# Twelve linear-attention layers: s in two equal halves, f32 for the first, f32r for the second, one batch in f32

**Profiler page.** How to read it: one execution, slowest core, us unless ns; L and a number is a source line. 1 busy time by engine, 2 the same in 40 slices (tenths; PEclk the granted TensorE clock), 3 DMA queues, 4 the chain that set the end, 5 groups by cost and what they waited for, 6 DMA issues and landing times.

```text
span 308.2 us, 9599 instructions
## 1 busy us (share of the span) xinstructions
PE 302.1 (98%) x4010; PEld 283.8 (92%) x4010; DVE 216.9 (70%) x651; ACT 192.0 (62%) x459; POOL 133.8 (43%) x142
## 2 busy tenths in 40 slices
PE   8999999999999999999999999999999999999994
PEld 8989999899998998989989999899998889999983
DVE  0477586676876768758677587676765997888874
ACT  3458667686585675865758668577586276444451
POOL 3064180480723806418045072360634663655533
PEclk9999999999999999999999999999999999999999
DMA  7603003030030210300203002020000000121112
GB/s 265 265 2 113 6 6 109 4 113 2 2 115 3 74 43 4 113 4 10 105 5 113 2 3 79 4 75 6 5 0 2 2 2 0 37 64 41 34 35 72
DMA packets 8908, 14.96 MB, mean 49 GB/s; under 512 B 800, under 2 KB 5280, under 8 KB 8864
## 3 DMA queue, kind: packets, MB, share of 16 engines
q1 hardware_dynamic: 8144, 13.34, 13.1%
q10 hardware_dynamic: 720, 0.99, 0.9%
HBM read 12.23 MB, written 2.10 MB: 46 GB/s over the span
## 4 chain that ended last, share of the span: by engine, by line
PE 96%; DMA 1%; DVE 1%; POOLq 0%; issue 0%; POOL 0%; ACT 0%; SPq 0%
PE ps L988 14%; PE ps L1097 14%; PE ps L1063 13%; PE ps L1218 7%; PE ps L946 6%; PE ps L945 6%; PE ps L944 6%; PE ps L1027 4%; PE ps L1007 4%; PE ps L1206 4%; PE ps L1207 4%; PE ps L1178 2%; PE ps L1038 2%; PE ps L961 2%; PE ps L1014 2%; PE ps L999 2%
## 5 line engine op out<-in xcount | busy, mean ns | idle before, releaser
L428 POOL TENSOR_TENSOR wq_lo<-w,wq_hi 128x512 fp32r<-128x512 f32 x12 | 15.3, 1279 | 112.7 <-ACT wq_hi L551 112.7
L466 POOL TENSOR_TENSOR step_lo<-step,step_hi 128x512 fp32r<-128x512 f32 (+1 forms) x44 | 48.9, 1144 | 13.4 <-ACT step_hi L574 13.4
L944 PE MATMUL ps<-state_hi,step_hi 128*128 128x258 f32 x154 | 44.4, 288 | 0.0
L946 PE MATMUL ps<-state_hi,step_lo 128*128 128x258 f32 x154 | 43.6, 283 | 0.0
L945 PE MATMUL ps<-state_lo,step_hi 128*128 128x258 f32 x154 | 43.5, 282 | 0.0
L988 PE MATMUL ps<-w,gram 128*128 128x128 f32 x352 | 42.8, 275 | 0.0
L988 PEld LDWEIGHTS ps<-w,gram 128*128 128x128 f32 x352 | 41.9, 192 | 0.6
L547 ACT COPY gk<-ps 128x512 f32<-128x512 f32 x48 | 28.1, 586 | 21.3 <-PE ps L988 21.3
L1097 PE MATMUL ps<-step,gram 128*128 128x128 f32 x320 | 40.6, 281 | 0.0
L574 ACT CAST step_hi<-step 128x512 fp32r<-128x512 f32 (+1 forms) x44 | 24.7, 566 | 24.7 <-DVE step L764 24.7
L1097 PEld LDWEIGHTS ps<-step,gram 128*128 128x128 f32 x320 | 37.3, 192 | 1.3
(11 more groups left out here) (148 smaller groups left out, 671.2 us busy)
## 6 DMA issues: line engine op xcount, KB each, us to landing
w<-weights SPq DMA_DIRECT2D x12, 592.5 KB, 3.8
xchan<-x_chan SPq DMA_DIRECT2D x8, 256.0 KB, 4.0
out<-xchan SPq DMA_DIRECT2D x7, 256.0 KB, 2.3
xt<-x_tok SPq DMA_DIRECT2D x4, 258.0 KB, 5.5
xt<-x_tok ACTq DMA_DIRECT2D x3, 258.0 KB, 5.3
fw_int<-ffn_weights SPq DMA_DIRECT2D x1, 576.0 KB, 5.0
cst<-consts SPq DMA_DIRECT2D x1, 147.5 KB, 6.9
xt<-x_tok SPq DMA_DIRECT2D x1, 129.0 KB, 2.6
```

The costliest lines, as they stand in the source:

```text
L466: nc.gpsimd.tensor_tensor(step_part(step_lo, g, True), step_part(step, g, True), step_part(step_hi_f, g, True), ALU.subtract).then_inc(ste ...
L944: nc.tensor.matmul(dst, l_hi, r_hi, start=True, stop=False)
L946: return nc.tensor.matmul(dst, l_lo, r_hi, start=False, stop=True)
```

**Old kernel.**

| what | value |
|---|---|
| median of three runs | 310.81 us |
| span of the profiled execution | 308.2 us |
| TensorE busy, share of the span | 302.1 us, 98% |
| VectorE, ScalarE, GpSimd busy | 216.9, 192.0, 133.8 us |
| idle time of TensorE that was put down to a wait (three waits, all in or ahead of the first layer) | 1.5 us |
| share of TensorE in the chain that ended last | 96% |
| from the start of the two B products to the start of N (158.02 to 158.66) | 0.64 us |
| from the start of the shift product to that of the next H product (143.84 to 143.98) | 0.14 us |

**Computes.**

```python
for i in range(12):
    q, k, v = split(x @ Wqkv[i].T + bqkv[i])          # 16 heads of 8
    att = einsum('bhqd,bhkd->bhqk', q, k) * scale     # no softmax
    y = einsum('bhqk,bhkd->bhqd', att, v)
    x = y @ Wproj[i].T + bproj[i] + x
x = layernorm(x0 + x)
x = layernorm(x + (silu(x @ wg.T) * (x @ wu.T)) @ wd.T)
```

**Patch.** N's first half is f32 in all four quadrants and its second half f32r, the passes with the low part of s last. N is now one stage with one signal at its end: no step is summed before all of N is done, and the first group is summed in two parts. The B product, of one batch instead of two, and the shift product stand behind N, ahead of H. Batch 14 goes through U in three f32r passes, with its B in them. The low parts of s are made one quadrant at a time, the splitting of s's fourth quadrant on GpSimd is gone, and ScalarE instead of VectorE copies B out. PSUM banks are dealt out anew, and the state's columns are put in another order.

```diff
-WHOLE = 2
+WHOLE = 1
 SPLIT = BATCHES - WHOLE
-SPLIT_PAIRS = PAIRS - 1
+STEPS = GROUPS + 1
+HALF = GROUPS // 2 * P
...
 # TensorE
-                def n_stage(h):
-                    if h == 0:
-                        pe.wait_ge(s_low_half_ready, at(1, 1))
-                        pe.wait_ge(s_high_half_ready, at(1, 1))
-                    else:
-                        pe.wait_ge(s_lo_ready, at(2, 2))
...
+                def n_first():
                     for i in range(QUADS):
+                        if i % 2 == 0:
+                            pe.wait_ge((s_low_half_ready, s_high_half_ready)[i // 2], at(1, 1))
+                        if i == 0:
+                            pe.wait_ge(s_high_half_ready, at(1, 1))
+                        for k in range(QUADS):
+                            r = slice(QUAD * k, QUAD * (k + 1))
+                            nc.tensor.matmul(ps[:, N_BANKS.start + k, 0:HALF], w[r, s, WQ + P * i:WQ + P * (i + 1)], s_rows[r, i, :],
+                                             start=i == 0, stop=i == QUADS - 1)
+                def n_rest():
...
+                    for i in range(QUADS):
+                        if i < QUADS - 1:
+                            pe.wait_ge(s_hi_ready, at(QUADS - 1, i + 1))
+                        else:
+                            pe.wait_ge(s_hi_last_ready, at(1, 1))
+                        one_pass(wq_hi, s_hi, i, first_pass=i == 0)
+                        if i == 0:
+                            pe.wait_ge(wq_lo_ready, at(1, 1))
+                        one_pass(wq_lo, s_hi, i)
+                    for i in range(QUADS):
+                        pe.wait_ge(s_lo_ready, at(QUADS, i + 1))
+                        done = one_pass(wq_hi, s_lo, i, last_pass=i == QUADS - 1)
+                    done.then_inc(n_done, 1)
...
-                s_stage(0)
-                s_stage(1)
+                s_stage((0, 1), S_FIRST, 0)
+                s_stage((2, 3), S_SECOND, GROUPS)
+                if last_layer:
+                    low_parts()
+                n_first()
+                n_rest()
                 if not first:
                     b_whole_stage()
-                if last_layer:
-                    low_parts()
-                n_stage(0)
-                n_stage(1)
+                shift_stage(s, at(1, 1))
...
 # VectorE
+                bq_sums()
+                add_identity(0, range(0, 2))
+                add_identity(0, range(2, GB))
...
+                add_identity(1)
+                take_shift()
+                add_identity(2)
+                add_identity(3)
```

More of the change, by code:

```diff
@@ L71 @@
 CCOLS = C_LOW + 1
-S_H, S_B, S_MU, SCOLS = 0, P, 2 * P, 2 * P + 2
+S_H, S_MU, S_B, SCOLS = 0, P, P + 2, 2 * P + 2
 def build(nc, x_tok, x_chan, weights, ffn_weights, consts, out):
@@ L90, in build @@
         WARM_BANK = 7
-        HALF_BANKS = (slice(0, 4), slice(4, 8))
+        S_FIRST, S_SECOND = slice(0, 4), slice(4, 8)
+        N_BANKS = slice(0, 4)
         GK_BANKS = (2, 3, 0, 1)
-        ROWS_BANK = 6
+        ROWS_BANK = 4
         M_BANKS = (6, 7, 4, 5)
[L96 to L108, removed]
+        H_BANKS = (4, 5, 6, 7)
+        SHIFT_BANK = 7
+        B_WHOLE_BANK = 6
+        PAIR_BANKS = (slice(2, 4), slice(0, 2), slice(4, 6), slice(6, 8))
+        A_BANKS = (4, 5, 3, 2)
+        NUB_FIRST_BANK, NU_ROWS_BANK, NU_PART_BANK = 6, 2, 5
+        NUB_BANKS = (4, 5, 6, 7)
+        Z_FIRST_BANKS = (7, 4)
+        Z_BANK, HT_BANK, DOWN_BANK = 0, 1, 2
+        GATE_BANKS, UP_BANKS = (4, 6, 3), (5, 7, 4)
         cst = sb("cst", [P, CCOLS])
@@ L132, in build @@
         step_hi_f = step_hi[:].bitcast(F32)
[L134 to L138, removed]
+        s_rows = sb("s_rows", [P, QUADS, HALF])
+        s_hi = sb("s_hi", [P, QUADS, HALF], F32R)
+        s_lo = sb("s_lo", [P, QUADS, HALF], F32R)
         wq_hi = sb("wq_hi", [P, QUADS * P], F32R)
@@ L248, in build @@
         s_high_half_ready = sem("s_high_half_ready")
-        s_quad_hi_ready = sem("s_quad_hi_ready")
-        s_quad_lo_ready = sem("s_quad_lo_ready")
         s_hi_ready = sem("s_hi_ready")
+        s_hi_last_ready = sem("s_hi_last_ready")
         s_lo_ready = sem("s_lo_ready")
@@ L320, in b_whole_out, with splits @@
         def b_whole_out(b):
[L321 to L328, removed]
+            return ps[:, B_WHOLE_BANK, P * b:P * (b + 1)]
+        def splits(e):
+            return min(2, SPLIT - 2 * e)
         def split_group(tile, g):
@@ L354, in by_group @@
             return part.rearrange("p (g b) k -> p g k b", b=GB)
[L356 to L360, removed]
         def pair_banks(e):
@@ L387, in _ @@
             for k in range(LAYERS - 2):
-                sp.wait_ge(n_done, 2 * k + 2)
+                sp.wait_ge(n_done, k + 1)
                 sp.wait_ge(shift_ready, k + 1)
@@ L412, in _ @@
             nc.gpsimd.memset(nu_means[:, :], 0.0).then_inc(zeros_set, 1)
-            nc.gpsimd.memset(state_lo_f[:, :, S_B:SCOLS], 0.0).then_inc(b_lo_ready, SPLIT_PAIRS)
+            nc.gpsimd.memset(state_lo_f[:, :, S_MU:SCOLS], 0.0).then_inc(b_lo_ready, PAIRS)
             nc.gpsimd.memset(minus_half[:, :], -0.5).then_inc(o_ready, 1)
@@ L449, in layer @@
                 if last:
-                    pool.wait_ge(b_lo_ready, at(SPLIT_PAIRS, SPLIT_PAIRS))
+                    pool.wait_ge(b_lo_ready, at(PAIRS, PAIRS))
                     pool.wait_ge(kdiag_ready, at(1, 1))
@@ L455, in layer @@
                     bq_products()
-                    split_quad()
                     for g in range(1, GROUPS):
@@ L465, in layer @@
                     pool.wait_ge(step_hi_ready, at(GROUPS, g + 1))
-                    nc.gpsimd.tensor_tensor(step_part(step_lo, g, True), step_part(step, g, True), step_part(step_hi_f, g, True),
+                    nc.gpsimd.tensor_tensor(split_group(step_lo, g), split_group(step, g), split_group(step_hi_f, g),
                                             ALU.subtract).then_inc(step_lo_ready, 1)
@@ L549, in layer @@
                 if not first:
-                    act.wait_ge(n_done, at(2, 0))
+                    act.wait_ge(n_done, at(1, 0))
                 nc.scalar.copy(wq_hi[:, :], w[:, s, WQ:WQ + QUADS * P]).then_inc(wq_hi_ready, 1)
                 act.wait_ge(s_done, at(2, 1))
-                nc.scalar.copy(s_rows[:, 0:2, :], s_banks(0)[:, 0:2, :]).then_inc(s_low_half_ready, 1)
+                nc.scalar.copy(s_rows[:, 0:2, :], ps[:, S_FIRST, 0:HALF][:, 0:2, :]).then_inc(s_low_half_ready, 1)
                 act.wait_ge(s_done, at(2, 2))
[L555 to L560, removed]
+                for i in range(QUADS - 1):
+                    nc.scalar.copy(s_hi[:, i, :], ps[:, S_SECOND.start + i, 0:HALF]).then_inc(s_hi_ready, 1)
+                if not first:
+                    act.wait_ge(b_whole_done, at(WHOLE, 0))
+                    nc.scalar.copy(b_whole[:, :, :], ps[:, B_WHOLE_BANK, 0:WHOLE * P].rearrange("p (b c) -> p b c", b=WHOLE))\
+                        .then_inc(b_whole_ready, WHOLE)
                 if last:
@@ L572, in step_high @@
                 def step_high(g):
-                    act.wait_ge(step_ready, at(GROUPS, g + 1))
-                    nc.scalar.copy(step_part(step_hi, g, True), step_part(step, g, True)).then_inc(step_hi_ready, 1)
+                    act.wait_ge(step_ready, at(STEPS, g + 2))
+                    nc.scalar.copy(split_group(step_hi, g), split_group(step, g)).then_inc(step_hi_ready, 1)
                 def h_high(g):
@@ L594, in layer @@
                     nc.scalar.copy(gram[:, 2 * e:2 * e + 2, :], ps[:, two, 0:P]).then_inc(gram_ready, 1)
-                    if e < SPLIT_PAIRS:
-                        nc.scalar.copy(state_hi[:, 2 * e:2 * e + 2, S_B:S_B + P], ps[:, two, P:2 * P]).then_inc(b_hi_ready, 1)
+                    nc.scalar.copy(state_hi[:, 2 * e:2 * e + splits(e), S_B:S_B + P],
+                                   ps[:, two.start:two.start + splits(e), S_B:S_B + P]).then_inc(b_hi_ready, 1)
             every_layer(layer)
@@ L678, in _ @@
             dve.wait_ge(b_set, 1)
-            dve.wait_ge(b_lo_ready, SPLIT_PAIRS)
+            dve.wait_ge(b_lo_ready, PAIRS)
             def a_part(g):
@@ L737, in layer @@
                 if not last:
-                    nc.vector.tensor_copy(by_group(state_hi[:, :, S_MU:SCOLS]), means_by_group).then_inc(mu_hi_set, 1)
+                    nc.vector.tensor_copy(by_group(state_hi[:, :, S_MU:S_B]), means_by_group).then_inc(mu_hi_set, 1)
                     dve.wait_ge(mu_hi_set, at(1, 1))
-                    nc.vector.tensor_tensor(by_group(state_lo[:, :, S_MU:SCOLS]), means_by_group,
-                                            by_group(state_hi_f[:, :, S_MU:SCOLS]), ALU.subtract).then_inc(mu_split, 1)
+                    nc.vector.tensor_tensor(by_group(state_lo[:, :, S_MU:S_B]), means_by_group,
+                                            by_group(state_hi_f[:, :, S_MU:S_B]), ALU.subtract).then_inc(mu_split, 1)
```

(150 more changed lines are left out.)

6 lines of the change are left out of this document (removed).

**After the run.** Change in run time: +2.6%.

The changed kernel took 318.58 us (median of four runs, 318.33 to 318.97) beside 310.51 us for the kernel before (four runs, 310.13 to 310.88). The ratio is 1.0259, 95% interval 1.0244 to 1.0273: slower by 8.07 us.

What follows compares the result with a forecast made beforehand. TensorE, busy 98% of the span, was taken to bound the kernel; -0.24 + 0.05 + 0.39 + 0.13 = +0.33 us a layer, about +4 us over twelve layers, gave 314.7 us, range 311.9 to 317.3.

Steps and rivals of the forecast that it cites:

- the added products: In each layer: fourth quadrant of N's first half in f32, +0.05 us; batch 14 of U in three passes, +0.13 us.
- The two hand-overs in a layer: Copy of s to N: N starts 0.24 us earlier; N to H: 0.53 us more wait, net +0.39 after fillers and shift.
- N starts 0.24 us earlier without B in front of it: Ahead of the wq times s products: with B behind, they start at about 158.42 instead of 158.66, but TensorE idles.
- The fourth quadrant in f32 costs 0.05 us: N's first half: one f32 quadrant, at best a little over 0.4 us, replaces three f32r passes of 0.36; +0.05 us.
- The rival, that it saves 0.14: Fourth quadrant, half of the strongest other way: f32 saves 0.14 us, terms cancel, 310.7 us; within 0.2% given 0.08.
- H starts 0.76 us behind the start of the last pass: N to H: last pass 0.30, sum of two batches 0.40, signal 0.06; 0.53 us more than the 0.23 before.
- The rival, that H starts right behind B and the shift product: N to H, other half of that way: H 0.61 us behind the last pass, 310.7 us; within 0.2% given 0.08.
- The shift product, taken out of the H products, returns 0.14: H products: the shift product leaves them to help fill the wait behind N, which returns 0.14 us a layer.
- Batch 14 costs 0.13 us: In U: batch 14 goes from f32, half of 0.45 us, to three passes of 0.36 us together, +0.13 us.
- So a layer costs 0.33 us more: Sum for one layer: -0.24 + 0.05 + 0.39 + 0.13 = +0.33 us; about +4 us over twelve layers.
- The splits on ScalarE and GpSimd come later but still ahead of U: Between N and U in each layer: splits finish later yet before U needs them; no time was added for them.
- The last layer: Last of twelve layers: it has no U, allowed for in the total of about +4 us.

**Why the prediction was right in direction and half the size.**

The forecast was 314.7 us, about 4 us more than before, in a range up to 317.3; measured were 318.58, +8.07. The direction was right, and the added products came out nearly as forecast. What failed is the rest of the sum, in two ways. The two hand-overs in a layer were mis-sized, the start of N (wq times s) behind the copy of s and the start of H (gram times step) behind N: 0.33 us a layer were forecast and 0.47 measured. And two things were put at nothing that cost time: ScalarE's casts of the FFN weights in two layers (0.8 us) and the late last store at the end (1.4 us).

The main cause of the slowdown is that no step is summed before all of N is done. H starts 0.84 us behind the start of N's last pass instead of 0.23, +0.61 us in a layer. With this one wait put into the kernel before, and nothing else, the kernel took 322.16 us, 11.3 us more, with TensorE waiting for the sum in every layer. Of its own 0.61 us the change wins back 0.33 in a layer, as the shift product leaves the H products (0.19) and N starts earlier after s (0.14). The products that it adds cost 0.20 us: 0.13 for batch 14 in three passes, 0.07 for the fourth quadrant in f32.

B and the shift product fill most of the gap behind N, but B is taken from the place where it hid the copy of s: TensorE now idles 0.44 us there in each of twelve layers, 5.2 us in all. In the kernel before, which has no such gap behind N, taking B away from that place cost 4.3 us with the same products, 0.9 of them by a wait at the new place. In the changed kernel, putting it back gained nothing beyond the noise (318.15 us), as TensorE then idles in front of H instead. A filler covers one wait.

Both halves of N now lie in the same four banks of PSUM, with TensorE writing the second half until the end; before, each half had four banks of its own. The Trainium skill, "PSUM — Partial Sum Buffer", section "PSUM bank collisions raise a hardware error", states that two engines may not be in one bank and quadrant of 32 partitions at a time, even at different columns. By this rule no sum could start earlier in these banks. No run here shows it, as in all of them the sum waits; the trace shows only that the first sum starts 0.72 us behind the start of N's last sixteen products.

Step by step:

- *N starts 0.24 us earlier without B in front of it.* Measured 0.14. The forecast let N start 0.04 us behind the end of the copy; it started 0.15 behind it. The first layer of the kernel before, which has no B, already showed 1.63 us from the start of s to the start of N, as all layers do after the change.
- *The fourth quadrant in f32 costs 0.05 us.* Nearly so: 0.07 us a layer in a run of this alone. The rival, that it saves 0.14, did not come true.
- *H starts 0.76 us behind the start of the last pass: 0.30 for the pass, 0.40 for the sum of two batches, 0.06 for a signal.* Measured 0.84: 0.31 for the pass, 0.05 to the start of the sum, 0.43 for the sum, 0.05 to H. There are two signals, and one was counted. The rival, that H starts right behind B and the shift product, did not come true either: with B out of the gap H still started 0.84 us behind.
- *The shift product, taken out of the H products, returns 0.14.* Measured 0.19.
- *Batch 14 costs 0.13 us.* Measured 0.13.
- *So a layer costs 0.33 us more, 0.18 of it added products and 0.15 the hand-overs.* Measured about 0.47, 0.20 of it products and 0.28 hand-overs. Over eleven intervals that is 1.5 us of the miss.
- *The splits on ScalarE and GpSimd come later but still ahead of U.* True of nine intervals, wrong in two. In two layers ScalarE also casts FFN weights, and these casts stood behind B's copy, which now waits for N's end: 0.8 us together. With B back in front both layers fell to the regular length. This term was missing.
- *The last layer.* By the terms of the forecast it costs 0.44 us from its N on. It cost 0.79 up to the first gate product. The shift product stood ahead of the next products there before, too, so nothing came back by it: from the start of N to those products are 4.29 us instead of 3.68. The other 0.18 us lie behind them.
- *Nothing changes behind the layers.* The start of the last down products to the end took 1.39 us more. The last store landed 3.2 us after its issue instead of 1.8. This too was missing; the f32 quadrant alone showed the same, +2.0 us of which its layers show 0.8.

Counted in the span, which grew by 8.25 us, the terms of the forecast make 4.1. The miss is about 1.5 in the hand-overs, 0.8 in the two cast layers, 0.35 in the last layer, 1.4 at the end and 0.1 ahead of the first N. The forecast was added up from one regular layer, and what stands in a few layers or once at the end was not looked at.

**What to carry to other kernels.**

When a stage has one signal at its end, the consumer's first operation is laid bare, whatever the engines' shares say: leave a signal at its half, and PSUM banks that let the reader in. A product that fills a wait is not work to be placed freely; before it moves, look at what it hides and at every engine that waits for its result, and at what stands behind that engine's wait in program order. And sum a change over the layers that differ as well as over the regular one.

**What the runs showed of the hardware.**

The end of a kernel can shift by over a microsecond with no change in its last instructions. Before the change, the last 64 KB store landed 1.8 us after its issue; after it, 3.2 us. In both, the instruction queue moved one packet of 16,384 bytes in the last few microseconds. Of this window, 6.2 us before and then 6.4 us after, the queue (packets, MB, share of sixteen engines' time) and the last issue:

```profile
q8 instruction: 1, 0.02, 1.1%
...
out<-xchan ACTq DMA_DIRECT2D x1, 64.0 KB, 1.8
```

```profile
q8 instruction: 1, 0.02, 1.6%
...
out<-xchan ACTq DMA_DIRECT2D x1, 64.0 KB, 3.2
```

1.6% of sixteen engines in 6.4 us is 1.6 us of one engine for that one packet. A 512-byte packet of the store takes some 0.03 us, and the last of them in the trace run on that store's queue after the packet has ended.

All eight traces have such a packet, and its place goes along with the landing. In the three kernels that land after 1.8 to 2.0 us it ends 0.47 to 0.79 us ahead of the store's first packet (before the change: it runs from 304.97 to 306.06, the store from 306.85). In the other five it is still running when the store's first packet moves (after the change: 312.96 to 314.55, the store from 313.78). The longer it then runs on, the later the store lands: 0.42, 0.77, 0.91, 1.40 and 1.48 us go with landings after 2.9, 3.2, 3.3, 3.5 and 3.6 us. That the packet holds the store up is the reading that fits; no run moved the packet alone.

The Trainium skill, "Runtime: NRT & Kernel Launch", section "Instruction fetch mechanics", says that a sequencer fetches its instructions in blocks of 16 KiB on a DMA queue of its own while it runs. The trace agrees in the size: 0.02 MB in one packet. By this a changed length of an instruction list would move the block that is fetched beside the last store. The number of matmul records on TensorE goes along with the late landings (3951 or 3962 instead of 4010), the number of instructions on GpSimd does not: with 24 of them put back, the landings stayed late, at 3.3 and 2.9 us. That TensorE's list is the cause was not shown.
